# Expert layer of a two-layer decoder: all eight experts on every token, or tokens gathered into 32-token slots

## The edit

Tokens are put into 32-token slots by expert. Eight slots belong to the experts in order (`n < NE`), seven spare slots take the tokens beyond the 32nd of an expert; the expert of each spare slot is computed on the chip (`EXPERT`), read into a register, and its weights are copied from there to a fixed place by ScalarE and VectorE (`spare_ug`) and GpSimd (`spare_down`). Counts, ranks and bases come from small bf16 matmuls and VectorE operations; `SEND` selects the tokens into `XG` by a matmul. Four groups of four slots (three in the last) go through up/gate, tanh, product, transpose, down, and `BACK` returns each group's rows to the token's places by a matmul onto the shared expert's output. One weight load of 566 columns is added.

```diff
-            for e in range(NE):
+            pe.wait_ge(sig["head_dve"], HEAD_DVE["own"])
+            mm(rank[:, 0, :], one16.to_broadcast([P, P]), OWN[:], start=True, stop=False)
+            pe.wait_ge(sig["head_dve"], HEAD_DVE["oh"])
+            mm(rank[:, 0, :], TRI[:], twice(0), start=False, stop=True)
+            for t in range(NT):
+                ins = mm(PS[0:CASES, COUNT_BANK, 0:1], OHB[:, t].rearrange("p e k -> p (e k)"), one16, start=t == 0, stop=t == 1)
+            ins.then_inc(*head("over"))
...
-            for i in range(2):
-                for part, c in enumerate((i, 2 + i)):
-                    for e in range(NE):
...
-                        ins = mm(bank(i, part * S, S), weight("ug")[:, e * 512 + c * P:e * 512 + c * P + P], XM[:, e, :],
-                                 start=e == 0, stop=e == NE - 1)
...
+            mm(bank(BASE_BANK, 0, 16), OVER[:].to_broadcast([CASES, P]), SPILL[0:CASES, :], start=True, stop=True).then_inc(*head("base"))
...
+            for part, (a, b) in enumerate(((0, S), (S, PLACES))):
                 for t in range(NT):
...
+                    ins = mm(bank(TURN_BANK[part], 0, b - a), X[:, t, :], SEND[:, t, a:b], start=t == 0, stop=t == 1)
+                ins.then_inc(*head(f"xg{part}"))
...
+            def group_ug(g):
+
+                if g >= 2:
+                    pe.wait_ge(sig["head_dve"], HEAD_DVE["ugx3" if g == 2 else "ugx6"])
+                    pe.wait_ge(sig["head_act"], HEAD_ACT["ugx1" if g == 2 else "ugx4"])
+                for j in range(SLOTS_OF[g]):
+                    a = (4 * g + j) * SLOT
+                    ins = mm(PS[j * SLOT:(j + 1) * SLOT, UG_BANK[g], :], XG[:, a:a + SLOT], expert_ug(g, j), start=True, stop=True)
+                ins.then_inc(*head(f"ug{g}"))
...
+            def group_down(g):
+
+                pe.wait_ge(sig["head_act"], HEAD_ACT[f"hmT{g}"])
+                if g >= 2:
+                    pe.wait_ge(sig["downx"], 4 if g == 2 else SPARES)
+                for c in range(2):
+                    for j in range(SLOTS_OF[g]):
+                        n = 4 * g + j
+                        w_ = weight("down")[:, (n * 2 + c) * D:(n * 2 + c + 1) * D] if n < NE else DOWNX[:, n - NE, c * D:(c + 1) * D]
+                        ins = mm(PS[j * SLOT:(j + 1) * SLOT, TURN_BANK[g], 0:D], HMT[:, g, c, j * SLOT:(j + 1) * SLOT], w_,
+                                 start=c == 0, stop=c == 1, skip_group_check=True)
...
+            def give_back(g):
+
+                pe.wait_ge(sig["head_act"], HEAD_ACT[f"yg{g}"])
+                pe.wait_ge(sig["back"], g + 1)
+                r = SLOTS_OF[g] * SLOT
+                for t in range(NT):
+                    ins = mm(bank(2 + t, 0, P), BACK[0:r, g, tile(t)], YG[0:r, g, :], start=False, stop=g == GROUPS - 1, skip_group_check=True)
+                    if g == GROUPS - 1:
+                        ins.then_inc(sig["d_ps"], 1)
...
+            group_ug(0)
+            group_ug(1)
+            shared_down()
+            pe.wait_ge(sig["head_act"], HEAD_ACT["xg1"])
+            turn_hidden5(0)
+            group_ug(2)
+            turn_hidden5(1)
+            group_ug(3)
+            group_down(0)
+            group_down(1)
+            turn_hidden5(2)
+            give_back(0)
+            group_down(2)
+            give_back(1)
+            turn_hidden5(3)
+            give_back(2)
+            group_down(3)
+            give_back(3)
...
 # ScalarE
+            def spare_ug(n):
+
+                e = nc.scalar.value_load(EXPERT[0:1, n:n + 1], min_val=0, max_val=NE - 1)
+                a = W_AT["ug"][0]
+                f(UGX[:, n, :], W[:, bass.ds(e * 512 + a, 512)], ACT.Copy).then_inc(*head(f"ugx{n}"))
...
+            act.wait_ge(sig["head_dve"], HEAD_DVE["at"])
+            f(AT16[:], AT[:], ACT.Copy).then_inc(*head("at16"))
+            spare_ug(0)
+            gathered(0, 0, S)
+            gathered(1, S, PLACES)
...
+            spare_ug(1)
+            hidden_tanh(0)
+            spare_ug(4)
+            hidden_tanh(1)
+            hidden_copy(0)
+            hidden_copy(1)
+            hidden_tanh(2)
+            hidden_tanh(3)
+            group_copy(0)
+            hidden_copy(2)
+            group_copy(1)
+            hidden_copy(3)
+            group_copy(2)
+            group_copy(3)
 # GpSimd
+            def spare_down(n):
+
+                e = g_.value_load(EXPERT[0:1, n:n + 1], min_val=0, max_val=NE - 1)
+                a = W_AT["down"][0]
+                g_.tensor_copy(DOWNX[:, n, :], W[:, bass.ds(e * 2 * D + a, 2 * D)]).then_inc(*did("downx"))
...
+            for n in range(4):
+                spare_down(n)
+            pool.wait_ge(sig["head_act"], HEAD_ACT["atr"])
+            back(0)
+            back(1)
+            for n in range(4, SPARES):
+                spare_down(n)
+            back(2)
+            back(3)
 # VectorE
+            for t in range(NT):
+                v.tensor_scalar(SEND[:, t, 0:PLACES], weight("place"), AT[:, t:t + 1], None, ALU.is_equal).then_inc(*head(f"send{t}"))
...
+            spare_ug(2)
+            spare_ug(3)
+            hidden5(0)
+            spare_ug(5)
+            spare_ug(6)
+            for g in range(1, GROUPS):
+                hidden5(g)
```

More of the change, by code:

```diff
@@ L20 @@
 BF16 = mybir.dt.bfloat16
+I32 = mybir.dt.int32
 ALU = mybir.AluOpType
@@ L40 @@
 NE, EH = 8, 256
+SLOT = 32
+SPARES = (S - 1) // SLOT
+GROUPS = 4
+PLACES = (NE + SPARES) * SLOT
+SLOTS_OF = (4, 4, 4, SPARES - 4)
+STEPS = 8
+CASES = NE * STEPS
 EPS = 1e-5
@@ L75, in on_diagonal @@
     return t == 0 or i % 2 == 1
-SINGLE_PS = {name: n + 1 for n, name in enumerate(("kc", "rmsT", "v1", "wsum", "cnT", "xk", "rc", "xv", "g", "rt", "us"))}
+SINGLE_PS = {name: n + 1 for n, name in enumerate(("kc", "rmsT", "v1", "wsum", "cnT", "xk", "rc", "xv", "g", "rt"))}
+HEAD_PS = {name: n + 1 for n, name in enumerate(("over", "rank", "base", "us", "xg0", "xg1", "at", "ug0", "ug1", "hmT0", "ug2", "hmT1", "ug3", "yg0", "yg1",
+                                                 "hmT2", "yg2", "hmT3", "yg3"))}
+HEAD_ACT = {name: n + 1 for n, name in enumerate(("ths", "at16", "ugx0", "xg0", "xg1", "atr", "ugx1", "thm0", "ugx4", "thm1", "hmT0", "hmT1", "thm2",
+                                                  "thm3", "yg0", "hmT2", "yg1", "hmT3", "yg2", "yg3"))}
+HEAD_DVE = {name: n + 1 for n, name in enumerate(("rcent", "own", "oh", "over", "expert", "at", "send0", "send1", "hs", "ugx2", "ugx3", "hm0", "ugx5",
+                                                  "ugx6", "hm1", "hm2", "hm3"))}
 CAUSAL_COUNT, causal_made = {}, [0, 0]
@@ L127 @@
     [("router", NE), ("ugs", 2 * EH), ("downs", 2 * D), ("ug", NE * 2 * EH), ("down", 2 * NE * D)],
+    [("place", PLACES), ("below", 4), ("limit", 1), ("spill", 2 * NE), ("own", 2 * NE), ("spare", (NE - 1) * SPARES)],
 )
@@ L287, in decoder_program @@
         FF = view(2, 2048, [FFC, S])
-        OHB = sb("OHB", [P, NT, NE], BF16)
-        XM = view(3, 0, [NE, S])
+        OHB = sb("OHB", [P, NT, NE, STEPS], BF16)
+        TRI = sb("TRI", [P, P], BF16)
+        OWN = sb("OWN", [P, 2 * NE], BF16)
+        SPILL = sb("SPILL", [P, 2 * NE], BF16)
+        OVER = sb("OVER", [CASES, 1], BF16)
+        RANK = sb("RANK", [P, NT, NE])
+        FAR = sb("FAR", [P, NT, NE])
+        AT = sb("AT", [P, NT])
+        AT16 = sb("AT16", [P, NT], F16)
+        PICK = sb("PICK", [1, SPARES, NE - 1])
+        EXPERT = sb("EXPERT", [1, 8], I32)
         HS = view(4, 0 * 512, [2, S])
         THS = view(4, 1 * 512, [2, S])
-        HM = view(4, 2 * 512, [2, S])
-        THM = view(4, 3 * 512, [2, S])
-        HME = view(0, 0, [2, NE, S])
+        UGX = view(0, 0, [SPARES, 2 * EH])
+        DOWNX = view(1, 0, [SPARES, 2 * D])
+        BACK = view(1, 2048, [GROUPS, S])
+        HMT = view(1, 3072, [GROUPS, 2, P])
+        SEND = view(2, 0, [NT, 512])
+        XG = view(2, 1024, [512])
+        YG = view(2, 1536, [GROUPS, D])
+        ATR = view(2, 2048, [S])
+        THM = view(3, 0, [GROUPS, S])
+        HM = view(3, 1024, [GROUPS, S])
         warm_up = sb("warm_up", [P, 1])
@@ L320, in decoder_program @@
         FF_BANK = (0, 0, 2, 0)
+        UG_BANK = (0, 5, 1, 4)
+        TURN_BANK = (6, 7, 0, 5)
+        COUNT_BANK, RANK_BANK, BASE_BANK, AT_BANK = 5, 7, 4, 4
         QUERIES, KEYS_ = range(2)
@@ L342, in halves, with counted, one @@
             return a.bitcast(BF16)[:, 1::2] if part == 0 else a.bitcast(F16)[:, 0::2]
+        def counted(semaphore, at):
+            made = [0]
+            def one(name):
+                made[0] += 1
+                assert at[name] == made[0]
+                return sig[semaphore], 1
+            return one
         block = st.enter_context(nc.Block())
@@ L367, in _ @@
             sp.dma_start(CONV.rearrange("p k n -> p (k n)"), convrows.to_broadcast([P, 3 * HID])).then_inc(sig["conv_in"], 16)
-            for n in (2, 3, 4):
+            for n in (2, 3, 4, 5):
                 load_w(n)
@@ L1003, in _ @@
```

(198 more changed lines are left out.)

## The computation

```python
def _L1_ffn_ref(x, up, gate, down, router, w_up_s, w_gate_s, w_down_s):
    x_ = x.reshape(b * t, c)                      # 256 tokens x 128 on a core
    logits = x_ @ router.T
    idx = jnp.argmax(logits, axis=-1)             # one of E = 8 experts
    onehot = jax.nn.one_hot(idx, router.shape[0], dtype=x.dtype)
    u = jnp.einsum('bc,ehc->ebh', x_, up)         # H = 256
    g = jnp.einsum('bc,ehc->ebh', x_, gate)
    h = jax.nn.silu(g) * u
    ye = jnp.einsum('ebh,ech->ebc', h, down)
    y = jnp.einsum('ebc,be->bc', ye, onehot)
    ys = jax.nn.silu(x_ @ w_gate_s.T) * (x_ @ w_up_s.T) @ w_down_s.T
    return (y + ys).reshape(b, t, c)
x = _layernorm(x + _L1_ffn_ref(x, ...), axis=-1)  # the output
```

## The kernel as it stood

| what | value |
|---|---|
| median of 3 runs | 198.79 us |
| profiled execution, its own time | 198.34 us |
| its span (slowest core; all cores 194.7 to 196.6) | 196.6 us |
| PE busy | 176.0 us (90%), 1653 matmuls |
| DVE busy | 138.7 us (71%) |
| ACT busy | 89.8 us (46%) |
| POOL busy | 83.2 us (42%) |
| chain that ended last, by engine | PE 73%, DVE 12%, ACT 7%, issue 3% |

### One profiled run, no edit

The page is one execution under the profiler, slowest core; times in us unless marked ns, Lnnn a source line. Parts: engine busy times, 40 slices in busy tenths (PEclk is TensorE's granted clock), DMA queues, the critical chain, the costliest instruction groups (busy, mean ns, idle before and its releaser), DMA issues.

```text
span 196.6 us, 4272 instructions; the slowest of 8 cores (194.7 to 196.6 us)
## 1 busy us (share of the span) xinstructions
PE 176.0 (90%) x1653; PEld 119.3 (61%) x1653; DVE 138.7 (71%) x352; ACT 89.8 (46%) x183; POOL 83.2 (42%) x113
## 2 busy tenths in 40 slices
PE   5998969688999789999985699999999999999991
PEld 4477756445744567568762244554465668889991
DVE  7578666569778777975698829888898585626163
ACT  3057874515502747646326875687664600010000
POOL 8835736799212020000222487767978731000002
PEclk9999999999999999999999969999999999999999
DMA  4899998000000000000000000000000000000000
GB/s 81 231 212 292 352 311 307 11 0 3 0 3 0 0 2 3 0 0 3 3 3 0 0 0 0 3 0 2 2 3 0 0 3 0 0 3 0 0 0 27
DMA packets 2037, 9.15 MB, mean 47 GB/s; under 512 B 353, under 2 KB 866, under 8 KB 1762
## 3 DMA queue, kind: packets, MB, share of 16 engines
q1 hardware_dynamic: 2018, 8.89, 15.7%
HBM read 8.76 MB, written 0.13 MB: 45 GB/s over the span
## 4 chain that ended last, share of the span: by engine, by line
PE 73%; DVE 12%; ACT 7%; issue 3%; DMA 2%; POOL 1%; POOLq 0%; DVEq 0%
PE PS L1028 7%; PE PS L912 7%; PE PS L902 4%; PE PS L505 3%; PE PS L465 3%; PE PS L903 3%; PE PS L609 3%; PE PS L1045 3%; PE PS L420 3%; PE PS L928 2%; DVE NMP L1586 2%; PE PS L514 2%; PE PS L436 2%; DVE NMW L1996 2%; PE PS L629 2%
## 5 line engine op out<-in xcount | busy, mean ns | idle before, releaser
L1354 POOL TENSOR_TENSOR SM<-SM,powm 128x1 f32<-128x1 f32 (+2 forms) x12 | 7.3, 612 | 49.2 <-DVE SM L1527 49.2
L1996 DVE TENSOR_REDUCE NMW<-PS 128x1 f16<-128x512 f32 x32 | 20.7, 686 | 7.7 <-PE PS L884 7.0
L1293 ACT ACTIVATE AREA<-PS,LN_LIFT 128x512 f32<-128x512 f32 x32 | 20.4, 684 | 6.8 <-PE PS L903 3.7
L1494 POOL TENSOR_TENSOR VP<-VP,AREA 128x512 f32<-128x512 f32 x16 | 20.4, 1272 | 6.5 <-ACT AREA L1293 5.7
L1073 ACT ACTIVATE AREA<-PS,LN_LIFT 128x512 f32<-128x512 f32 (+1 forms) x24 | 14.6, 632 | 18.1 <-PE PS L469 10.9
L1586 DVE TENSOR_REDUCE NMP<-PS 128x4 f16<-128x512 f32 (+2 forms) x24 | 14.4, 625 | 4.7 <-PE PS L437 4.6
L912 PE MATMUL PS<-AREA,VX 128*64 128x256 f32 x128 | 15.5, 385 | 0.0
L902 PE MATMUL PS<-AREA,KHL 128*128 128x512 f16 x32 | 13.0, 406 | 2.1 <-ACT AREA L1286 2.1
L2009 DVE RECIPROCAL V<-PS 128x256 f32<-128x256 f32 x8 | 14.1, 1758 | 1.1 <-PE PS L921 0.8
L1028 PE MATMUL PS<-AREA,W 128*128 128x256 f32 x64 | 14.3, 379 | 0.0
L1490 POOL TENSOR_TENSOR VP<-AREA 128x512 f32<-128x512 f32 x8 | 10.3, 1286 | 8.5 <-ACT AREA L1293 8.5
(11 more groups left out here) (320 smaller groups left out, 418.8 us busy)
## 6 DMA issues: line engine op xcount, KB each, us to landing
W<-in_w SPq DMA_DIRECT2D x1, 3460.0 KB, 28.5
W<-in_w SPq DMA_DIRECT2D x1, 1888.0 KB, 18.7
AREA<-in_convrows SPq DMA_DIRECT2D x1, 768.0 KB, 13.1
AREA<-in_w SPq DMA_DIRECT2D x1, 512.0 KB, 7.8
R<-in_rows SPq DMA_DIRECT2D x1, 512.0 KB, 9.7
W<-in_w SPq DMA_DIRECT2D x1, 416.0 KB, 12.9
W<-in_w SPq DMA_DIRECT2D x1, 259.0 KB, 6.1
W<-in_w SPq DMA_DIRECT2D x1, 256.0 KB, 4.4
```

The costliest lines, as they stand in the source:

```text
L1293: f(PX[:, c % 2, kt, :], bank(3 + (NK * c + kt) % 2), ACT.Exp, scale=float(XD) ** -0.5, bias=LN_LIFT[:]).then_inc(*did("px"))
L1494: g_.tensor_tensor(XS[:, c % 2], XS[:, c % 2], PX[:, c % 2, kt], ALU.add).then_inc(*did("xadd" if kt == NK - 1 else None))
L1996: v.tensor_reduce(NMW[:, c, m:m + 1], bank(1 + n % 2 if n else 3), AX.X, ALU.max, negate=True).then_inc(*did("xmax"))
```

## Measured

Run time went down by 3.4%.

The changed kernel takes 192.3 us (median of 10 runs, 190.96 to 195.21) against 198.85 us for the kernel before in the same comparison; the ratio is 0.9659, 95% interval 0.9628 to 0.9689. Forecast were 191.3 us, range 187.5 to 195.8. The ratio and its interval leave out the executions in which one die ran slower at a lower granted clock (those of 194.6 us and more after the change, the one of 202.53 us before it), so the ratio is not exactly that of the medians.

The account below looks back on a forecast made before the run. TensorE bound the old expert stage; afterwards a chain of small steps and three queues would. Stage 16.3 us against 24.8, plus 1.0 us for closing normalisation, net -7.5 us: 191.3 us, range 187.5 to 195.8.

Parts of the forecast that it names:

- The overlap: Expert matmuls: four column tiles overlap, since 32-wide matmuls of L505 take 43 ns each where 128-wide ones of L1045 take 114 ns.
- Dense stage bound by TensorE: Old expert layer: the chain after the choice of experts is almost wholly TensorE, 24.8 us to the last expert matmul.
- TensorE needs about 8 us instead of 22: Expert layer: new expert matmuls 2.6 and 1.3 us, with gathering, turning and giving back about 8 us instead of 22.
- So TensorE stops being the bound: Expert layer after the change: a chain of small steps and three queues take over from TensorE as the bound.
- The sum of 16.3 us for the stage: Expert layer after the choice: small steps, shared product, VectorE's copies and hidden products, last group and handovers, 16.3 against 24.8 us.
- The last part: End of the expert layer: last group's turn, copy, down, copy and give-back about 2 us, handing over between engines 1.7 us.
- Plus 1.0 us for the closing normalisation: After the expert layer: both output tiles end together, so the first's closing normalisation no longer hides, plus 1.0 us.
- The way to a slower kernel: Expert layer: register loads and copies cost 2 us and more each, idle TensorE loses clock; about 200 us, slower chance 0.08.

## Review

### Why the time was right and the account of it was not

**The gain comes from four matmuls running at once in four column tiles of TensorE**, that is, 32-wide matmuls issued in a row that write PSUM rows 0 to 31, 32 to 63, 64 to 95 and 96 to 127. Between the choice of experts and the first output sum TensorE is busy 15.12 us instead of 22.95 us, and the second output sum comes 7.01 us earlier. The overlap was forecast from 32-wide matmuls elsewhere in the kernel, and it holds: the up/gate products went from 14.3 to 4.0 us, the down products from 7.3 to 2.8 us. With the same narrow matmuls sent to a single column tile, all writing rows 0 to 31, they took 13.5 and 7.1 us, and the kernel 205.6 us, 3% slower than before the change, where with four tiles it takes 192.3 us. Gathering tokens by expert alone removes hardly any streamed columns (7,680 + 3,840 for 8,192 + 4,096) and is a loss. The Trainium skill, page "TensorEngine Tiling (Array Packing)", section "Theoretical Speedup", gives up to 4x for a small dimension of at most 32. The runs here show 13.5/4.0 = 3.4x for matmuls of 512 columns and 7.1/2.8 = 2.5x for those of 128.

**Dense stage bound by TensorE: right.** With the matmuls of half of the experts left out of the old kernel, 8.7 us went from the stage for the 10.5 us of matmuls; the rest went into the shared expert's tanh and products and into VectorE's masked copies, which then stood on the path.

**"TensorE needs about 8 us instead of 22": the step that was mis-sized.** It is busy 15.1 us between the choice and the first output sum. The shared expert's products (2.2 us up, 1.2 us down) are in that figure and not in the 22 us; without them it is 11.7 us. The expert products were put at 2.6 + 1.3 = 3.9 us and take 6.8 us. The up/gate and down matmuls were counted from the code for the new kernel (15 and 30) but from the profile's rows, as 64 and 64, for the old one, where 64 records are 32 f32 matmuls. The price, 43 ns for a 32-wide record of 128 columns, came from rows too. At two records for each matmul the same 43 ns give 5.2 + 2.6 us, near the measured 4.0 + 2.8. Gathering tokens into slots, turning (transposing) the hidden values and giving rows back to the tokens take 1.9 + 1.6 + 2.7 = 6.2 us, where about 4 us were left for them. These times of groups overlap in part, so they add up to more than 11.7 us.

**"So TensorE stops being the bound": wrong.** TensorE is busy 15.1 of 16.85 us there. Adding 13.8 us of TensorE work (one tile for four) made the stage from the choice to the first output sum 13.4 us longer. Taking away all fourteen copies of spare weights with their register loads on three engines made it 0.80 us shorter; taking away the loads alone 0.54 us. VectorE's four copies do stand on the chain of waits for more than 3 us, but behind them TensorE waits for VectorE's hidden products only 0.7 us; without them this wait is gone and TensorE's other work stands on the chain in their place. No run takes TensorE work out of the changed kernel, so what that would give is not measured.

**The sum of 16.3 us for the stage: right by luck, as errors cancel.** The forecast added up a chain of small steps, VectorE's queue and a last part; measured are 16.85 us to the first output sum. Routing and the shared expert's product, put at 3.6 + 1.2 = 4.8 us, take 4.7 us (167.8 to 172.4 us), though the chain there runs mostly through TensorE's shared up products and ScalarE's tanh, not through the routing. VectorE's spare-weight copies with their register loads were guessed at 1.1 us each and take about 0.8; and only two of the four pairs of hidden products (tanh times gate and up) lie before the chain passes to TensorE. Together the copies and the pairs, put at 7.8 us, take 4.8 us (172.4 to 177.2 us). The last part, put at 3.7 us, takes 7.4 us (177.2 to 184.6 us), as TensorE then has the last up/gate group, all down products, three of the four turns and the give-backs still to do.

**"Plus 1.0 us for the closing normalisation": right.** VectorE's steps of the first tile's normalisation now stand ahead of the second tile's sum; before the change they ran while TensorE worked. The sums of the two tiles now come 0.94 us apart, where they were 1.79 us apart, and the part behind the second stays 4.1 us; so the second tile gains 7.01 us, the first only 6.16.

**The way to a slower kernel**, register loads and copies of 2 us and more each and a TensorE that idles and loses its clock, did not come: a register load with its address work costs about 0.4 us, not 2, and TensorE, busy 90% of the stage, kept its granted clock of 1.00 until its last matmul.

### What to carry to other kernels

Narrow matmuls pay when they fall into different column tiles: put the four slots of a pass side by side in PSUM rows 0, 32, 64 and 96 and issue them in a row; gathering for its own sake may stream as many columns as the dense form. Count an engine's new work and its old work in the same unit, all from rows or all from the code. A wait that stands on the chain is worth at most what the next queue leaves free: here more than 3 us on the chain were worth 0.8 us, and the wait of the busiest engine behind them, 0.7 us, was already close to that in the trace.

### What the runs showed of the hardware

- An f32 matmul leaves two records. In one tile those of 512 columns follow each other every 0.44 us (7.06 us for 16), in four tiles every 0.13 us (4.0 us for 30); those of 128 columns every 0.12 and 0.047 us. The mean duration of one record of 512 columns, 592 to 604 ns, is the same in both and does not show the overlap.
- Reading a register from SBUF and setting the address costs VectorE about 0.4 us ahead of a copy: the load's own piece is 0.19 to 0.22 us, a copy with its load takes 0.76 to 0.83 us in the queue and the copy alone 0.43 us. With fixed places in place of the loads, on all three engines, the stage was 0.54 us shorter.
- On GpSimd a compare of 128x256 against a per-partition value took 1.0 us, a plain copy of the same size 0.45 us.
